# The tail of an audio network in rounds of two groups with four stages in flight

## What was changed

The tail goes through its groups in rounds of two instead of four, but its buffers have four slots. A group now passes through four parts in four successive rounds: `front`, `first` (norm, queries, keys, values), `second` (scores to residual) and `experts`, each with two PSUM banks of its own; there are eleven rounds, all written out. The tail's weights are loaded at the start of the MLP's block, and GpSimd adds up the experts there. One DMA per clip gathers both layers' matrices. Inverse roots are one power on GpSimd in place of ScalarE's root and VectorE's reciprocal; GpSimd also does both layer norms and adds the output bias. The sums of the softmax come from a column of ones in `Vt`. TensorE turns the features straight from `F`.

```diff
-W = 4
+W = 2
+SLOTS = 4
...
+LAG = {"front": 2, "first": 1, "second": 0, "experts": -1}
+def groups(k, part):
+    first = (k + LAG[part]) * W
+    return [q for q in range(first, first + W) if 0 <= q < NG]
...
         @block.sync            # of the MLP's block
+            for dst, name in ((tail.wx[:, :, :, :], "wr"), (tail.wsh[:, :, :], "ws"), (tail.wattn[:, :, :], "attn"),
...
+                sp.dma_start(dst, a[name]).then_inc(tail.loaded, 16)
         @block.gpsimd          # of the MLP's block
+            pool.wait_ge(tail.loaded, 16 * TAIL_LOADS)
+            for part in range(2):
+                shared_part = tail.wsh[:, part, :].unsqueeze(1).broadcast_to([P, NE, EW])
+                nc.gpsimd.tensor_tensor(tail.wx[:, part], tail.wx[:, part], shared_part, ALU.add).then_inc(tail.summed, 1)
...
         @block.sync            # of the tail
+            for q in range(S):
+                fetch(q)
+            for q in range(NG):
+                sp.wait_ge(o_ready, q + 1)
+                sp.dma_start(out[q * GS:(q + 1) * GS].rearrange("b c d -> c b d"), O[:, q % S]).then_inc(stored[q % S], 16)
+                if q + S < NG:
+                    fetch(q + S)
...
         @block.gpsimd
+            def inverse_root(norm, n, q):
+                pool.wait_ge(constants, 1)
+                pool.wait_ge(var_eps[norm], q + 1)
+                nc.gpsimd.tensor_tensor(sd[:, q % S, norm, 1, 0:n], sd[:, q % S, norm, 0, 0:n], power[:, 0:n], ALU.pow)\
+                    .then_inc(invroot[norm], 1)
+            def layer_norm(i, H, q):
+                inverse_root(1 + i, GS, q)
+                pool.wait_ge(invroot[1 + i], q + 1)
+                until(pool, norm_turned[1 + i], q - S + 1)
+                for c in range(GS):
+                    ins = nc.gpsimd.tensor_scalar(Xa[:, q % S, i, c, :], H[:, q % S, c, :], mv[:, q % S, 1 + i, c, 0:1],
+                                                  sd[:, q % S, 1 + i, 1, c:c + 1], ALU.subtract, ALU.mult)
+                ins.then_inc(normed[1 + i], 1)
...
+            for k in rounds:   # each line of this list: for q in groups(k, part)
+                layer_norm(0, H0) of "first"; inverse_root(0, 2) of "front"; weights of the next round's "front";
+                layer_norm(1, H1) of "second"; with_bias of "second"
...
         @block.vector
+            def residual(q):
+                dve.wait_ge(attended, q + 1)
+                sums = second_bank(q)[:, 0:GS * (D + 1)].rearrange("p (b d) -> p b d", b=GS)
+                nc.vector.reciprocal(psum_[:, q % S, :], sums[:, :, D]).then_inc(inv_sum, 1)
...
+            for k in rounds:
+                maxima of "second"; moments_first of "first"; features, moments_pooled of "front"; values of "first";
+                residual of "second"; norm_pooled of "front"; moments_second of "second"; outputs of "experts"
...
         @block.tensor
+            for k in rounds:
+                turn_normed(1) of "experts"; scores(0) of "second"; turn_pooled of "first"; scores(1) of "second";
+                hidden0(0), hidden0(1) of "experts"; turn_features of "front"; hidden(0) of "experts";
+                turn_normed(0) of "first"; turn_probs of "second"; pool_time of "front"; queries_keys of "first";
+                hidden(1) of "experts"; attend of "second"; values of "first"; outputs of "experts"
...
         @block.scalar
+            for k in rounds:
+                turned(1) of "experts"; first of "first"; hidden0 of "experts"; probs of "second"; hidden(0) of "experts";
+                turned(0) of "first"; probs_t of "second"; queries_keys of "first"; hidden(1) of "experts"
```

More of the change, by code:

```diff
@@ L171, in audio_kernel, with __init__, sb @@
         bank = [ctx.enter_context(nc.psum_tensor(f"bank{i}", [P, 512], F32)) for i in range(8)]
-        with ExitStack() as mlp:
-            weights = [mlp.enter_context(nc.sbuf_tensor(*x)) for x in
+        with ExitStack() as kept:
+            weights = [kept.enter_context(nc.sbuf_tensor(*x)) for x in
                        (("R", [P, 4, T0], BF16), ("W1", [P, 2, DM], F32R))]
             convolutions(nc, a, ctx, bank, F, cols, ident, weights)
-            importance_mlp(nc, a, ctx, bank, F, cols, ident, shared, weights)
-        pool_attend_experts(nc, a, ctx, bank, F, cols, ident, shared, out)
+            tail = TailWeights(nc, ctx, kept)
+            importance_mlp(nc, a, ctx, bank, F, cols, ident, shared, weights, tail)
+            pool_attend_experts(nc, a, ctx, bank, F, cols, ident, shared, tail, out)
+class TailWeights:
+    def __init__(self, nc, ctx, kept):
+        def sb(name, shape, dt=F32):
+            return kept.enter_context(nc.sbuf_tensor(name, shape, dt))
+        self.route = sb("route", [1, B], I32)
+        self.wattn = sb("wattn", [P, 3, P])
+        self.bv = sb("bv", [P, 2, P])
+        self.bo = sb("bo", [P, D])
+        self.wi = sb("wi", [P, P])
+        self.wo = sb("wo", [P, D])
+        self.wx = sb("wx", [P, 2, NE, EW])
+        self.wsh = sb("wsh", [P, 2, EW])
+        self.loaded = ctx.enter_context(nc.semaphore("tail_in"))
+        self.summed = ctx.enter_context(nc.semaphore("experts_sum"))
+TAIL_LOADS = 9
 def convolutions(nc, a, outer, bank, F, cols, ident, mlp_weights):
@@ L1056, in _ @@
         def _(pool):
+            pool.wait_ge(tail.loaded, 16 * TAIL_LOADS)
+            for part in range(2):
+                shared_part = tail.wsh[:, part, :].unsqueeze(1).broadcast_to([P, NE, EW])
+                nc.gpsimd.tensor_tensor(tail.wx[:, part], tail.wx[:, part], shared_part, ALU.add).then_inc(tail.summed, 1)
+            pool.wait_ge(tail.summed, 2)
+            mats = tail.wx[:, :, :, 0:P].rearrange("p l e h -> p (l e) h")
+            nc.gpsimd.tensor_tensor(mats, mats, ident[:, :].unsqueeze(1).broadcast_to([P, 2 * NE, P]), ALU.add)\
+                .then_inc(tail.summed, 1)
             pool.wait_ge(imp_in, 32)
             pool.wait_ge(half.ready, 2)
-            for q in range(W):
-                pooling_weights(nc, pool, half, shared, E, wm_steps, q * 3, q, q)
+            for q in range(SLOTS):
+                pooling_weights(nc, pool, shared, E, wm_steps, q * 3, q, q)
         @block.scalar
@@ L1201, in pool_attend_experts @@
         half, buffers, E = halves[1], importance_buffers(sb, 1), pooling_buffers(sb, 1)
[L1202 to L1237, removed]
+        S = SLOTS
+        FT = sb("FT", [P, S, GS, P])
+        st = sb("st", [P, S, 3, GS, 6])
+        mv = sb("mv", [P, S, 3, GS, 2])
+        sd = sb("sd", [P, S, 3, 2, GS])
+        power = sb("power", [P, GS])
+        Xn = sb("Xn", [P, S, 2, P])
+        H0 = sb("H0", [P, S, GS, D])
+        Xa = sb("Xa", [P, S, 2, GS, D])
+        XT = sb("XT", [P, S, 2, 2, P])
+        QK = sb("QK", [P, S, 2, 2, P])
+        Vt = sb("Vt", [P, S, GS, D + 1])
+        mx = sb("mx", [P, S, 2, GS])
+        PR = sb("PR", [P, S, GS, P])
+        psum_ = sb("prob_sums", [P, S, GS])
+        PT = sb("PT", [P, S, GS, P])
+        H1 = sb("H1", [P, S, GS, D])
+        H1b = sb("H1b", [P, S, GS, D])
+        GW = sb("GW", [P, S, GS, 2, EW])
+        HF = sb("HF", [P, S, 3, GS, P])
+        O = sb("O", [P, S, GS, D])
+        constants = sem("constants")
         wm_steps = sem("wm_steps")
@@ L1269, in pool_attend_experts, with front_bank, first_bank, second_bank @@
         hidden_ready = [sem(f"hidden_ready{i}") for i in range(3)]
-        experts_in = [sem(f"experts_in{h}") for h in range(W)]
+        experts_in = [sem(f"experts_in{h}") for h in range(S)]
         out_done = sem("out_done")
         o_ready = sem("o_ready")
[L1273 to L1300, removed]
+        stored = [sem(f"stored{h}") for h in range(S)]
+        def front_bank(q):
+            return bank[q % W]
+        def first_bank(q):
+            return bank[W + q % W]
+        def second_bank(q):
+            return bank[2 * W + q % W]
+        def expert_bank(q):
+            return bank[3 * W + q % W]
+        rounds = range(-LAG["front"], ROUNDS + 1)
         block = ctx.enter_context(nc.Block())
@@ L1321, in _ @@
[L1321 to L1329, removed]
+            sp.wait_ge(tail.summed, 3)
@@ new lines, in fetch @@
+            def fetch(q):
+                until(sp, hidden_ready[2], q - S + 1)
+                for c in range(GS):
+                    e = sp.value_load(tail.route[0:1, q * GS + c:q * GS + c + 1], min_val=0, max_val=NE - 1)
+                    src = tail.wx[:, :, bass.ds(e, 1), :].rearrange("p l o w -> p l (o w)")
+                    sp.dma_start(GW[:, q % S, c, :, :], src).then_inc(experts_in[q % S], 16)
+            for q in range(S):
[5 more added lines that the diff above has]
+                    fetch(q + S)
@@ L1331, in _ @@
+            for h in range(S):
+                sp.wait_ge(stored[h], 16 * (NG // S))
         @block.gpsimd
         def _(pool):
[L1334 to L1339, removed]
@@ L1350, in weights @@
[L1350 to L1363, removed]
```

(250 more changed lines are left out.)

238 lines of the change are left out of this document (71 added, 167 removed).

## The program it belongs to

```python
cs = cumsum(imp)                                  # per clip, 128 steps, sums to 64
p = maximum(cs[:, :, None] - arange(64), 0)       # wmat: differences of p
pooled = einsum('btn,btc->bnc', wmat, f)
h = relu(_cnorm(pooled.T))                        # [64 clips, 128 channels, 64]
h = h + attention(_layernorm(h))                  # 128 tokens of width 64 per clip
h = h + experts(_layernorm(h))                    # one of 16 experts per clip, two layers,
                                                  # shared expert added, then Wo
```

## Baseline

| | before |
|---|---|
| median of 3 runs | 1337.56 us (1336.7 to 1338.51) |
| the profiled execution | 1339.2 us, span 1337.4 us |
| granted TensorE clock over the span | 0.887 |
| TensorE, VectorE, ScalarE, GpSimd busy | 1122.4, 804.2, 662.1, 195.5 us |
| TensorE busy from 1100 to 1150 us | 28.36 of 50 us |
| TensorE busy from 1300 to 1338 us | 22.98 of 38 us |

### Its profile

The page is one execution under the profiler, slowest core; times in us unless marked ns, Lnnn a source line. Parts: engine busy times, 40 slices in busy tenths (PEclk is TensorE's granted clock), DMA queues, the critical chain, the costliest instruction groups (busy, mean ns, idle before and its releaser), DMA issues. The chain is left out here.

```text
span 1337.4 us, 17356 instructions
## 1 busy us (share of the span) xinstructions
PE 1122.4 (84%) x5161; PEld 811.0 (61%) x5178; DVE 804.2 (60%) x1828; ACT 662.1 (50%) x1317; POOL 195.5 (15%) x618
## 2 busy tenths in 40 slices
PE   4660889999999999999999953899999956688786
PEld 3550556666666666666666631677777735577676
DVE  7997355667766667766667756433333438755831
ACT  1443345566555566555566532333443425465564
POOL 1344000111000111000111100000000337331000
PEclk9555889999999999999999975899999977687786
DMA  3234211111111111111110100000000020111212
GB/s 140 65 95 124 83 54 40 40 52 43 40 54 40 42 52 41 40 54 42 44 48 27 40 1 1 0 0 1 1 2 1 1 81 1 57 47 41 69 49 57
DMA packets 57425, 57.27 MB, mean 43 GB/s; under 512 B 15127, under 2 KB 49411, under 8 KB 56835
## 3 DMA queue, kind: packets, MB, share of 16 engines
q1 hardware_dynamic: 56514, 56.11, 13.7%
q10 hardware_dynamic: 832, 0.20, 0.1%
HBM read 36.16 MB, written 11.53 MB: 36 GB/s over the span
## 5 line engine op out<-in xcount | busy, mean ns | idle before, releaser
L779 PE MATMUL bank<-A,wc 128*128 128x512 f32 x1536 | 439.3, 433 | 17.6 <-POOL A L378 17.6
L779 PEld LDWEIGHTS bank<-A,wc 128*128 128x128 f32 x1536 | 295.9, 193 | 95.8 <-POOL A L378 34.0
L624 DVE SCALAR_TENSOR_TENSOR A<-bank,A 128x512 fp32r<-128x512 f32 x256 | 171.6, 681 | 159.6 <-ACT A L451 159.3
L451 ACT ACTIVATE A<-bank 128x512 fp32r<-128x512 f32 x256 | 151.5, 600 | 136.0 <-PE bank L765 130.8
L1148 PE MATMUL bank<-Z,W 128*128 128x512 f32 x768 | 182.0, 393 | 4.3 <-issue 4.3
L799 PE MATMUL bank<-A,wc 128*128 128x512 f32 x576 | 165.3, 434 | 5.5 <-POOL A L388 5.4
L1148 PEld LDWEIGHTS bank<-Z,W 128*128 128x128 f32 x768 | 145.5, 190 | 36.4 <-issue 4.7
L1074 ACT ACTIVATE Z<-bank,cols 128x512 f32<-128x512 f32 x128 | 87.8, 690 | 148.6 <-PE bank L1148 148.6
L462 ACT ACTIVATE Y<-bank,bc 128x512 f32<-128x512 f32 x112 | 77.0, 688 | 133.2 <-PE bank L779 88.9
L765 PE MATMUL bank<-R,W 108*128 108x512 bf16 x256 | 101.7, 399 | 37.3 <-DMA R<-scratch 32.5
L799 PEld LDWEIGHTS bank<-A,wc 128*128 128x128 f32 x576 | 111.4, 195 | 32.7 <-POOL A L388 11.7
(11 more groups left out here) (161 smaller groups left out, 1407.0 us busy)
## 6 DMA issues: line engine op xcount, KB each, us to landing
R<-scratch SPq DMA_DIRECT2D x192, 144.0 KB
scratch<-S SPq DMA_DIRECT2D x44, 192.0 KB, 2.1
GW<-wx SPq DMA_DIRECT2D x128, 64.5 KB, 1.9
xs<-in_xpad SPq DMA_DIRECT2D x1, 2562.5 KB, 11.4
wx<-in_wr SPq DMA_DIRECT2D x1, 2064.0 KB
out<-O SPq DMA_DIRECT2D x16, 128.0 KB, 2.0
wraw<-in_wconv SPq DMA_DIRECT2D x1, 1024.0 KB, 5.4
R<-in_mlp SPq DMA_DIRECT2D x1, 1024.0 KB, 4.9
```

What stands on the lines that cost most here:

```text
L451: nc.scalar.activation(A0[:, slot, 0, r, 1:T1 + 1], P0[r % 2][:, :], ACT.Relu).then_inc(h0_high, 1)
L624: nc.vector.scalar_tensor_tensor(A0[:, slot, 1, r, 1:T1 + 1], P0[r % 2][:, :], 0.0, A0[:, slot, 0, r, 1:T1 + 1].bitcast(F32), ALU.max, ALU ...
L779: mm = nc.tensor.matmul(CONV[s % 2][:, :], wc[:, w, tap, :], A0[:, s % 2, x, r, o:o + T1], start=(n == 0), stop=(n == 23))
```

## On the chip

Run time went up by 5.1%.

| | before | after |
|---|---|---|
| median | 1338.03 us (4 runs) | 1406.49 us (4 runs, 1405.62 to 1407.86) |
| ratio | | 1.0512, 95% interval 1.0494 to 1.053 |
| span of the profiled execution | 1337.4 us | 1403.5 us |
| TensorE, VectorE, ScalarE, GpSimd busy | 1122.4, 804.2, 662.1, 195.5 us | 1139.5, 777.0, 639.8, 315.1 us |

The account below looks back on a forecast made before the run. TensorE bounds the running tail, but each two-group round ends in a loop over VectorE and GpSimd. Tail begins near 1086 us, filling rounds lead to 1136, five full rounds add 150, three emptying ones end at 1352 us; range 1318 to 1376.

Parts of the forecast that it names:

- the early loads: At the tail's start: taking weight loads and first gathered experts off the path gains some 30 us.
- the five full rounds: Middle of the tail: rounds of two groups at about 30 us each, adding 150 us after 1136 us.
- the three filling rounds: Start of the tail, from near 1086 us: about 9, 16 and 25 us, leading to 1136 us.
- the three emptying ones: End of the tail: rounds of 27, 22 and 17 us, ending it at 1352 us.
- GpSimd's "some 1.5 us" at a border: Power and norm on GpSimd at a round's end, estimated from 721 ns for 520 elements.
- The loop at the border: Each round's end passes VectorE, then GpSimd, before TensorE's next round; a full round takes about 30 us, against 25 us.
- a landing at 1173.7 us: In the kernel before, the load taken as bringing the first gathered experts, on the path before TensorE bounds the tail.
- the forecast's 1086 us: The time near which the tail begins in the changed kernel.
- The rival, rounds at TensorE's own 24 us: Round ends overlap with the next round, so full rounds cost 24 us: about 1318 us; chance of faster 0.28.

## Review

### Why the prediction was wrong

It said 1352 us, slower than before, since the borders of the two-group rounds (the loop at the end of each, over VectorE and GpSimd back to TensorE) would cost more than the early loads bring. The direction came out, and not only by the norms on GpSimd: without them and without the powers the kernel still took 1356.85 us, beside some 1337 us before. The size did not come out: 1406.49 us. In the profiled execution, with a span of 1403.5 us, the five full rounds took 178.1 us instead of the forecast's 150 us, the tail's start came 6.4 us later, the three filling rounds took 59.5 us instead of 50 us, and the three emptying ones 73.5 us instead of 66 us.

The main cause of the loss is the layer norm on GpSimd, which lies on TensorE's path twice in every round. With only the norm instructions put back on VectorE the kernel took 1364.33 us, so they cost 42.2 of the 68.5 us that the kernel lost.

- **The step that failed: GpSimd's "some 1.5 us" at a border.** It was an estimate, scaled down from the 721 ns of 520 elements, and counted once. Measured, a power of four numbers takes 1.03 us and the four norm instructions of a group 2.27 us, and the second group's stand behind the first's: 6.8 us from the first power to TensorE's turn. The scaling by elements does not hold here: a 64-element norm instruction took 584 ns, and the 520-element instruction of the estimate, another one, 622 ns in the same kernel. The same 6.8 us come a second time in the middle of the round, for the first norm, where the sum had no term: TensorE idled 2.3 us there in a full round, behind the second group. A full round lasted 35.3 us, not 30 us: 23.5 us on TensorE up to the end of `values`, 5.0 us on VectorE and 6.8 us on GpSimd, where the forecast had 22, 5.7 and 1.5 us.
- **The loop at the border was right; that 30 us also fits the kernel with the norms on VectorE is in part luck.** The forecast gave a full round of two groups 30 us, against 25 us before. With the norms on VectorE it lasted 30.6 us, but of other parts: 21.1 us on TensorE, 5.0 us on VectorE, and 4.5 us for the powers on GpSimd, the norm and `outputs` on VectorE. With neither powers nor norms on GpSimd (a reciprocal in the power's place, the pooling weights held where they were) the kernel still took 1356.85 us. Moving two steps of VectorE behind the border, in the kernel with norms on VectorE, brought 14.0 us, to 1350.29 us, with TensorE's idle time there falling from 7.7 to 5.8 us.
- **The early loads were mis-sized the other way.** The forecast had some 30 us from loads and gathers off the path. Moved alone into the kernel before, loads and sums brought 6.0 us. The forecast took a landing at 1173.7 us for that of the first gathered experts; it was the fourth group's, and TensorE had begun with the first three at 1168.33 us. The chain of waits followed the sync queue back over 31 us of issues, but it names only what released the last wait; TensorE itself had idled 2.7 us there. Another 3.1 us of the gain came from VectorE, which no longer added up the experts ahead of a norm that TensorE waited for.
- **A term that was missing:** TensorE began the tail at 1092.4 us, 6.4 us later than the forecast's 1086 us. GpSimd's sums during the MLP held up VectorE, whose 0.69 us subtraction took 8.60 us beside an 8.29 us addition. With the additions cut into 64 pieces the changed kernel took 1401.76 us, 4.7 us less. The Trainium skill, SBUF — State Buffer, in the section on its two separate sides, states that VectorE and GpSimd share one pair of ports, that it is locked for a whole instruction, and that the loser "fully blocks". This case's trace agrees, with 8.60 beside 8.29 us.
- **The rival, rounds at TensorE's own 24 us, was wrong:** no full round of two groups came near it in any of these kernels. The shortest lasted 28.0 us, with two steps of VectorE moved behind the border.

Put together, and if the parts add up, which no run shows, 42.2 us for the norms on GpSimd and 4.7 us for its large sums leave about 28 us between the two-group form (1364.33 less 4.7, some 1360 us) and the kernel before with early loads (1331.63 us). Five full rounds at 30.6 us instead of 24.7 us make 29.5 us, which is of that size. The two moved steps show 14.0 us of it at the border. Not all of the longer round is waiting: in the kernel with the norms on VectorE TensorE is busy 22.8 us for two groups, at a granted clock of 0.72, and in the kernel before 21.2 us at 0.81; after a border at which TensorE had idled 7.7 us the clock stood at 0.50 (its lower level, 1.2 GHz) from 1235.1 to 1243.0 us, and rounds of two groups have twice as many borders as rounds of four. How the rest divides between this, the powers (7.5 us net of the reciprocals that stood in for them), the three filling and the three emptying rounds, and the waits at the border was not tried one by one.

### What to carry to other kernels

Small instructions are priced by their own kind, not scaled from larger ones: moving work to an idle engine pays only where that engine's latency is not in the loop, and a loop is found by following one group through all the lists of one round. When a transfer stands in the chain of waits, its price is the idle time of the engine that waited, not the length of the chain's stretch on the queue. And whatever is freed on one engine lets the next one's work shift in time: look at what it now runs beside.

### What the runs showed of the hardware

VectorE's norm instructions between two places in SBUF took longer with GpSimd's work beside them: eight of them took 1.86 us alone, 2.95 us beside a power and the addition of the output bias, and 4.50 us beside the pooling weights. A norm instruction of 64 elements took 584 ns on GpSimd. On VectorE alone it took 1.86 us for eight, 233 ns each, a factor of 2.5. The Trainium skill, GPSIMD Engine Reference, in its section on elementwise accounting, has GpSimd about twice as slow as VectorE for an addition of 2048 elements. This trace shows a like factor, 1.8, for the largest sum: 8.29 us on GpSimd for 4096 elements, 4.68 us on VectorE before. Cut into 64 pieces, the three sums took GpSimd 31.6 us instead of 16.7 us. The powers took 0.71 us for two numbers and 1.03 us for four.
